# Four stages of a vision network in one block: recurrence, output projection, normalisation and forward transform, images in teams of four

### What does this kernel compute?

```python
def _L2_conv_ref(x, ...):                      # layer 3
    xn = _layernorm(x, ln_g, ln_b)
    xz = jnp.einsum('bhwc,dc->bhwd', xn, w_in).reshape(B, H * W, -1)
    x_inner, z = jnp.split(xz, 2, axis=-1)
    fwd = _bigru(x_inner, ...)                 # 256 steps, both directions
    bwd = jnp.flip(_bigru(jnp.flip(x_inner, 1), ...), 1)
    y = jax.nn.silu(fwd + bwd) * jax.nn.silu(z)
    y = jnp.einsum('bld,cd->blc', y, w_out).reshape(B, H, W, C)   # output projection
    return x + y

def _L3_conv_ref(x, w1, b1, norm1_w, norm1_b, ...):               # layer 4
    residual = x
    xn = _layernorm(x, norm1_w, norm1_b)
    xf = jnp.fft.rfft2(xn, axes=(1, 2), norm='ortho')             # forward transform
    o1 = jnp.einsum('bhwni,hwnio->bhwno', xf, w1c) + b1c
    o1 = jax.lax.complex(jax.nn.relu(o1.real), jax.nn.relu(o1.imag))
    xs = jnp.fft.irfft2(o1, s=(h, w), axes=(1, 2), norm='ortho')
    xm = _layernorm(xs, norm2_w, norm2_b)
    mlp_out = gelu(xm @ mlp_w1 + mlp_b1) @ mlp_w2 + mlp_b2
    return xs + residual + mlp_out
```

### What does the change do?

The projection and the forward transform no longer have blocks of their own. Their programs stand at the end of the recurrence block, and each engine goes on to them when its own part of the recurrence is done; semaphores hold the order.

- TensorE runs three unneeded matmuls on zeros (`keep_clock`) after the last recurrence step, then waits for the last `y_gate` piece. In one loop it multiplies image k by the output weights and image k - 6 by `dft`.
- VectorE, in one loop, adds image k to `x`, normalises image k - 5 and takes the statistics of image k - 1. After every fourth image the statistics of that team's eight tiles are finished (`finish_group_start`, ScalarE's Sqrt, `finish_group_end`).
- The sign flip moves from VectorE to GpSimd.
- The clearing of the padding of `o_freq` moves to the block ahead of the recurrence. Of the weight padding only the small pieces that the recurrence wrote are cleared again.
- SyncE loads the bias once all 16 projections are done, and the block ends when it has landed.
- The transform's banks become 4 and 5, and `dc_shift` gets a buffer of its own.

```diff
@@ -118,6 +118,27 @@
     act.activation(s.tmp[:, 3, :], s.tmp[:, 1, :], ACT.Sqrt).then_inc(dev_ready, 1)
+def finish_group_start(dve, s, tiles, n, base, sem, var_ready):
+    mean_even, mean_odd = s.raw[:, tiles, 1], s.raw[:, tiles, 4]
+    diff, var, quarter = (s.tmp[:, j, tiles] for j in range(3))
+    dve.tensor_tensor(diff, mean_even, mean_odd, ALU.subtract).then_inc(sem, 1)
+    dve.tensor_tensor(s.mean[:, tiles], mean_even, mean_odd, ALU.add).then_inc(sem, 1)
+    dve.tensor_tensor(var, s.raw[:, tiles, 2], s.raw[:, tiles, 5], ALU.add).then_inc(sem, 1)
+    dve.wait_ge(sem, base + 3)
+    dve.scalar_tensor_tensor(quarter, diff, 0.25, diff, ALU.mult, ALU.mult).then_inc(sem, 1)
+    dve.tensor_scalar(var, var, 1.0 / n, LN_EPS, ALU.mult, ALU.add).then_inc(sem, 1)
+    dve.tensor_scalar(s.mean[:, tiles], s.mean[:, tiles], 0.5, None, ALU.mult).then_inc(sem, 1)
+    dve.wait_ge(sem, base + 6)
+    dve.tensor_tensor(var, var, quarter, ALU.add).then_inc(var_ready, 1)
+def finish_group_end(dve, s, tiles, base, sem, dev_ready, group):
+    dve.wait_ge(dev_ready, group + 1)
+    dve.reciprocal(s.rstd[:, tiles], s.tmp[:, 3, tiles]).then_inc(sem, 1)
+    dve.wait_ge(sem, base + 7)
 def build(nc, A):
...
@@ -175,6 +196,7 @@
         mix_w = sb("mix_w", [C, FREQS, 2, BS])
         stats = Stats(sb, "stats")
+        dc_shift = sb("dc_shift", [C, 1])
         x_rows = sb("x_rows", [P, 2, 4 * C])
         rows = [x_rows[:, j, :].rearrange("p (t c) -> p t c", c=C) for j in range(2)]
         h_cols = sb("h_cols", [P, 2, BANK])
@@ -849,6 +871,7 @@
         s_sum, s_var, s_dev = sem("gn_sum"), sem("gn_var"), sem("gn_dev")
+        all_cleared = sem("gn_cleared")
         rows_ready, turned, placed, joined = sem("gn_rows"), sem("gn_turned"), sem("gn_placed"), sem("gn_joined")
         T_BANKS = (bank[0], bank[1], bank[6], bank[7])
         with nc.Block() as block:
@@ -856,7 +879,9 @@
             def _(pool):
                 pool.memset(work[:, :, :], 0.0)
-                pool.memset(scratch[:, :], 0.0)
+                pool.memset(scratch[:, :], 0.0).then_inc(all_cleared, 1)
+                pool.wait_ge(all_cleared, 1)
+                pool.memset(o_freq[C:P, :, :, :], 0.0)
             @block.vector
             def _(dve):
...
@@ -966,6 +991,21 @@
             return m, m % 2, slice(first, first + run), TOK // 2 + run * (k + 1)
         last_slots = [state_slot(TOK + 2 * m + 1) for m in range(4)]
+        out_done, added = sem("go_out"), sem("go_added")
+        OUT_BANK = bank[0:4]
+        s_sum, s_var, s_dev = sem("ft_sum"), sem("ft_var"), sem("ft_dev")
+        rows_ready, spec_done, placed_spec = sem("ft_rows"), sem("ft_spec"), sem("ft_placed")
+        shift_ready, bias_loaded, s_stats = sem("ft_shift"), sem("ft_bias"), sem("ft_stats")
+        SP_BANK = bank[4:6]
+        w_cols = FSTEP * 2 * C
+        full_w = [place.rearrange("p (f o) -> p f o", o=C)
+                  for place in (scratch[:, 0:w_cols], scratch[:, w_cols:2 * w_cols], work[:, 1, 0:w_cols])]
+        spec_step = work[:, 0, 0:3 * FSTEP * PLANES].rearrange("p (j s) -> p j s", j=3)
+        TEAM = 4
+        GROUP_TILES = TEAM * HALVES
+        lag_rows, lag_spec = TEAM + 1, TEAM + 2
+        state_slots = last_slots[-1][0] + 1
         with nc.Block() as block:
             @block.gpsimd
             def _(pool):
@@ -993,6 +1033,15 @@
                 recurrence(pool, step, turns=4)
                 for slot in last_slots:
                     gate_by_state(slot)
+                pool.wait_ge(y_ready, state_slots)
+                pool.wait_ge(gate_state, state_slots)
+                pool.memset(scratch[C:P, 0:512 + 3 * cols_n], 0.0)
+                pool.memset(work[C:P, 1, 0:cols_n], 0.0).then_inc(padding_clear, 1)
+                pool.wait_ge(padding_clear, 10)
+                for i in range(IMAGES):
+                    pool.wait_ge(placed_spec, i + 1)
+                    pool.tensor_scalar(spec[:, :, 0, i], spec[:, :, 2, i], -1.0, None, ALU.mult)
             @block.tensor
             def _(pe):
@@ -1068,6 +1117,36 @@
                 recurrence(pe, step, turns=2 * stride)
+                pe.wait_ge(gate_ready, TOK // 4)
+                pe.wait_ge(loaded["mix"], counts["mix"])
+                keep_clock(pe, bank[7], zeros, 3)
+                pe.wait_ge(y_ready, state_slots)
+                for k in range(IMAGES + lag_spec):
+                    if k < IMAGES:
+                        at_least(pe, added, k - 3)
+                        for h in range(HALVES):
+                            for q in range(2):
+                                op = pe.matmul(OUT_BANK[k % 4][:, h * C:(h + 1) * C], y_gate[:, q, h * P:(h + 1) * P, k],
+                                               gru_out[0:C, q, :], start=(q == 0), stop=(q == 1))
+                        op.then_inc(out_done, 1)
+                    if k >= lag_spec:
+                        i = k - lag_spec
+                        pe.wait_ge(rows_ready, i + 1)
+                        at_least(pe, placed_spec, i - 1)
+                        for h in range(HALVES):
+                            op = pe.matmul(SP_BANK[i % 2][0:C, 0:SPEC], rows[i % 2][:, h, :], dft[:, h, :], start=(h == 0), stop=(h == 1))
+                        op.then_inc(spec_done, 1)
+            @block.sync
+            def _(sp):
+                sp.wait_ge(loaded["mix"], counts["mix"])
+                sp.wait_ge(out_done, IMAGES)
+                parts = CORNERS * 2
+                for r in range(parts):
+                    sp.dma_start(mix_out[r * IMAGES:(r + 1) * IMAGES, :],
+                                 bass.AP(A["mix_b"].tensor, r * mix_out.shape[1], [[0, IMAGES], [1, mix_out.shape[1]]])).then_inc(bias_loaded, 16)
+                sp.wait_ge(bias_loaded, 16 * parts)
             @block.scalar
             def _(act):
                 act.preload_act_table_set("sigmoid_and_others")
@@ -1099,6 +1178,21 @@
                 recurrence(act, step, turns=2 * stride)
                 for slot in last_slots:
                     state_sigmoid(slot)
+                act.preload_act_table(ACT.Sqrt)
+                for k in range(1, IMAGES + lag_spec + 1):
+                    if k <= IMAGES and k % TEAM == 0:
+                        team = k // TEAM - 1
+                        tiles = slice(team * GROUP_TILES, (team + 1) * GROUP_TILES)
+                        act.wait_ge(s_var, team + 1)
+                        act.activation(stats.tmp[:, 3, tiles], stats.tmp[:, 1, tiles], ACT.Sqrt).then_inc(s_dev, 1)
+                    if k > lag_spec:
+                        i = k - lag_spec - 1
+                        act.wait_ge(spec_done, i + 1)
+                        for q in range(2):
+                            op = act.activation(spec[:, :, 1 + q, i], SP_BANK[i % 2][0:C, q * FREQS:(q + 1) * FREQS],
+                                                ACT.Copy, scale=cols[:, F1_G:F1_G + 1])
+                        op.then_inc(placed_spec, 1)
             @block.vector
             def _(dve):
...
@@ -1138,124 +1232,38 @@
                 for slot in [state_slot(TOK - 1)] + last_slots:
                     y_product(slot)
-        out_done, added = sem("go_out"), sem("go_added")
-        OUT_BANK = bank[0:4]
-        with nc.Block() as block:
-            @block.sync
-            def _(sp):
-                sp.wait_ge(loaded["mix"], counts["mix"])
-            @block.tensor
-            def _(pe):
-                for i in range(IMAGES):
-                    at_least(pe, added, i - 3)
-                    for h in range(HALVES):
-                        for q in range(2):
-                            op = pe.matmul(OUT_BANK[i % 4][:, h * C:(h + 1) * C],
-                                           y_gate[:, q, h * P:(h + 1) * P, i],
-                                           gru_out[0:C, q, :], start=(q == 0), stop=(q == 1))
-                    op.then_inc(out_done, 1)
-            @block.vector
...
-            def _(dve):
-                for k in range(IMAGES + 1):
+                dve.tensor_scalar(dc_shift[:, :], cols[:, F1_B:F1_B + 1], float(SIDE), None, ALU.mult).then_inc(shift_ready, 1)
+                for k in range(IMAGES + lag_rows):
                     if k < IMAGES:
                         dve.wait_ge(out_done, k + 1)
                         two = x[:, k * 2:k * 2 + 2, :]
                         dve.tensor_tensor(two, OUT_BANK[k % 4][:, 0:2 * C].rearrange("p (t c) -> p t c", c=C), two, ALU.add)\
                            .then_inc(added, 1)
-                    if k >= 1:
+                    if k >= lag_rows:
+                        i = k - lag_rows
+                        if i % TEAM == 0:
+                            team = i // TEAM
+                            tiles = slice(team * GROUP_TILES, (team + 1) * GROUP_TILES)
+                            finish_group_end(dve, stats, tiles, 7 * team, s_sum, s_dev, team)
+                        at_least(dve, spec_done, i - 1)
```

(147 more changed lines are left out.)

### What does the profiler show before the change?

The page is one execution under the profiler, slowest core; times in us unless marked ns, Lnnn a source line. Parts: engine busy times, 40 slices in busy tenths (PEclk is TensorE's granted clock), DMA queues, the critical chain, the costliest instruction groups (busy, mean ns, idle before and its releaser), DMA issues. The chain is left out here.

```text
span 1132.5 us, 48586 instructions
## 1 busy us (share of the span) xinstructions
PE 1012.8 (89%) x21310; PEld 735.7 (65%) x21310; DVE 631.6 (56%) x2172; ACT 488.9 (43%) x1518; POOL 346.4 (31%) x728
## 2 busy tenths in 40 slices
PE   2999999888888697899999999999999998887898
PEld 0999877566666475666666666666666666854556
DVE  8444563489998635444444444444554545368641
ACT  0122355377777453544444344344444444034253
POOL 7000011278888512111111111233333333124320
PEclk9999999999999898799999999999999999579999
DMA  6500000000000000000000000000000000041101
GB/s 206 136 1 1 1 1 1 2 2 2 2 3 2 1 1 1 3 5 4 5 4 4 5 4 5 4 5 5 4 5 4 4 5 5 1 63 33 33 15 42
DMA packets 13489, 17.87 MB, mean 16 GB/s; under 512 B 8873, under 2 KB 11676, under 8 KB 12926
## 3 DMA queue, kind: packets, MB, share of 16 engines
q1 hardware_dynamic: 12522, 12.49, 4.6%
q10 hardware_dynamic: 756, 2.28, 0.5%
HBM read 11.42 MB, written 1.57 MB: 11 GB/s over the span
## 5 line engine op out<-in xcount | busy, mean ns | idle before, releaser
L1010 PE MATMUL bank<-gru_wx,x_norm_t 128*16 128x96 f32 x4096 | 154.6, 248 | 0.0
L1124 DVE TENSOR_TENSOR scratch<-scratch,bank 128x96 f32<-128x96 f32 x256 | 65.1, 254 | 140.8 <-ACT scratch L1083 139.5
L1083 ACT ACTIVATE scratch<-bank 128x96 f32<-128x96 f32 x256 | 64.3, 251 | 176.4 <-PE bank L1016 176.4
L1016 PE MATMUL bank<-gru_wh,scratch 128*16 128x96 f32 x4096 | 135.9, 250 | 1.2 <-DVE scratch L1131 0.6
L1016 PE MATMUL bank<-gru_wh,work 128*16 128x96 f32 x4096 | 136.1, 249 | 0.2 <-issue 0.2
L1016 PEld LDWEIGHTS bank<-gru_wh,scratch 128*16 128x16 f32 x4096 | 74.5, 95 | 61.9 <-DVE scratch L1131 58.9
L1131 DVE TENSOR_TENSOR scratch<-bank,work 96x64 f32<-96x64 f32 x256 | 56.5, 221 | 95.0 <-PE bank L1062 95.0
L1056 PE MATMUL bank<-pick,scratch 128*32 128x64 f32 x1536 | 80.5, 231 | 27.5 <-DVE scratch L1124 18.2
L1056 PEld LDWEIGHTS bank<-pick,scratch 128*32 128x32 f32 x1536 | 39.3, 108 | 92.4 <-DVE scratch L1124 92.2
L1010 PEld LDWEIGHTS bank<-gru_wx,x_norm_t 128*16 128x16 f32 x4096 | 95.9, 97 | 0.1
L983 POOL COPY arena<-work 96x32 f32<-96x32 f32 x128 | 26.6, 208 | 223.9 <-DVE work L1135 223.9
(11 more groups left out here) (163 smaller groups left out, 2042.9 us busy)
## 6 DMA issues: line engine op xcount, KB each, us to landing
arena<-in_mix_b SPq DMA_DIRECT2D x8, 216.0 KB, 8.9
arena<-arena SPq DMA_DIRECT2D x36, 48.0 KB
arena<-in_x_nat ACTq DMA_DIRECT2D x4, 384.0 KB, 4.9
x<-in_x_win SPq DMA_DIRECT2D x1, 1536.0 KB
out_x<-x SPq DMA_DIRECT2D x8, 192.0 KB, 1.9
mix_w<-in_mix_w SPq DMA_DIRECT2D x1, 1296.0 KB, 11.9
gru_wih<-in_gru_wih SPq DMA_DIRECT2D x2, 432.0 KB
conv_k<-in_conv_k ACTq DMA_DIRECT2D x1, 672.0 KB, 7.5
```

The lines of the kernel that those rows point to most:

```text
L1010: pe.matmul(out[32 * c:32 * c + IMAGES, :], x_norm_t[:, s if c < 2 else TOK - 1 - s, :], gru_wx[:, c, gate * C:(gate + 1) * C], start=True ...
L1016: op = pe.matmul(out[32 * c:32 * c + IMAGES, :], state[:, c, :], gru_wh[:, c, gate * C:(gate + 1) * C], start=start, stop=stop, skip_group ...
L1083: act.activation(reset, R_PS, ACT.Sigmoid).then_inc(factors_ready, 1)
L1124: dve.tensor_tensor(gated, reset, N_PS, ALU.mult).then_inc(gated_ready, 1)
```

### How fast was the old version?

| | |
|---|---|
| median of three runs | 1130.49 us |
| profiled execution | 1134.27 us, span 1132.5 us |
| PE busy, share of the span | 1012.8 us, 89% |
| DVE / ACT / POOL busy | 631.6 / 488.9 / 346.4 us |
| last matmul of the recurrence to the first of the projection | 963.64 to 967.78 us |
| output projection block, TensorE | 967.78 to about 995.9 us |
| forward transform block | 997.2 to about 1024.4 us |

### What was expected?

TensorE's loop, VectorE nearly as busy, then the bias loads were to bound the merged block. Mixer start moves from 1024.6 to 1009, less 1 us for the mixer's clock: about 15 us gained, so 1115.5 us, range 1109 to 1121.

### What happened to the run time?

Run time stayed within half a per cent, up by 0.16%.

The changed kernel takes 1132.97 us (median of 18 runs, 1130.85 to 1134.33) against 1130.93 us for the kernel before (18 runs, 1130.04 to 1132.69). The ratio is 1.0016, with a 95% interval of 1.0009 to 1.0023. The forecast was 1115.5 us.

What follows compares the result with a forecast made beforehand.

Steps and rivals of the forecast that it cites:

- The pace of the projection at full clock: Output projection on TensorE: an image of eight matmul records takes about 0.95 us at full clock.
- The clock: TensorE before the projection: about 2.8 us of zeros matmuls fill its wait almost wholly, giving the projection full clock.
- The bias loads end the block: End of merged block: loads start with the last projection, need about 13 us, and end the block at about 1008.5.
- GpSimd has time for the moved memset: Block ahead of the recurrence: the 4 us memset moved there falls where GpSimd has time.
- The merging itself: Projection and transform in one loop: mixer starts at 1009 instead of 1024.6, a gain of about 15 us.
- The sum: First projection to mixer: last projection done at 995.3, bias loads at about 1008.5, mixer start at 1009.
- The strongest way to a slower kernel: Merged loop: clock stays at 0.50, an image costs 1.74 + 1.92 us, time is 1132; chance of slower 0.03.

### Why was the prediction wrong?

It forecast 1115.5 us, 15 us less, and 1132.97 us were measured, 0.16% more than before (interval of the ratio 1.0009 to 1.0023). The main cause is that the output projection on TensorE did not get faster: an image takes 1.74 us at half clock in the kernel before and 1.77 us at full clock in the changed kernel, where 0.95 us had been forecast. The merged loop, from the first projection to the issue of the bias loads behind the last, took 38.4 us in place of the 27.5 us forecast.

- **The pace of the projection at full clock: wrong, and the largest term.** The step put it at 0.95 us an image, from the mlp's matmul records of the same width, 0.12 us each. Those have weights that lie side by side in memory; the projection's lie 64 bytes apart. With only the weights stored side by side an image took 1.03 us at a granted clock of 1.00, and a turn of the loop, projection and transform of one image, 1.84 us in place of 2.58 us. In the forecast's terms, the six images at the start of the loop took 1.75 us each in place of 1.0, and the ten turns behind them 2.58 us each in place of 2.1: 4.5 + 4.8 = 9.3 of the 10.9 us that the loop is too long. Most of the rest lies in the first transform, which took 2.13 us at half clock, and in the two team boundaries, where a turn took 3.38 us (988.36 to 991.74). The weights side by side alone shortened the loop by 5.6 us, to 32.8; the other 5.3 us stayed. The Trainium skill, page "SBUF — State Buffer", section "Specifications (TRN2)", gives cachelines of 16 bytes and says that each cross to a new line pays a penalty. A step of 64 bytes crosses each time, and the two paces agree with it.
- **The clock: wrong.** The zeros matmuls behind the last recurrence step were to hold 2.4 GHz. They ran at 1.00 until 967.8; after a wait of 1.1 us the projections began, and the granted clock was at 0.50 from about 970.4 to 984. With the weights side by side it fell as well, behind a wait of 1.6 us, so it can fall without slow loads; what makes it fall was not isolated. With strided weights the fall costs the projection almost nothing, since it takes 1.7 us an image at either clock. With weights side by side an image took 1.71 us at half clock and 1.03 us at full clock. So each limit hid the other.
- **The bias loads end the block: right, their length mis-sized.** They were put at 13 us from the first issue, and took 16.7: the eight issues take 3.2 us from first to last, and the slowest landing takes 13.5 us from its issue. The longest landing had been counted from the first issue. The engines were done at 1019.8 and the mixer started at 1024.4. With the loads moved ahead of the projection, into a buffer that the recurrence has done with, the kernel took 1127.84 us, 0.9974 of the kernel before, where the change alone is 1.0016: 4.7 us.
- **GpSimd has time for the moved memset: wrong.** GpSimd had, but VectorE had not. Its first four normalised tiles took 3.59 us in place of 1.05 us behind the memset, and the recurrence started 2.6 us later within its stretch. The prediction had named this slowing for another place, and not looked for it here. With the memset put back behind the recurrence the kernel took 1130.48 us, 0.9998 of the kernel before: 2.0 us.
- **The merging itself: right in direction.** From the first projection to the last sign flip 50.9 us passed (968.92 to 1019.83), against 56.9 us from the first projection to the mixer before. These 6 us were more than given back: 4.6 us in the wait for the bias and 2.6 us by the memset, 7.2 us together.
- **The sum.** The last projection was expected at 995.3, and the bias issue, which follows it, came at 1007.3. Of these 12 us 1.1 are the later first projection and 10.9 a slower loop. The loads add 16.7 - 13 = 3.7. That makes 15.7 us, and in the trace the mixer started at 1024.4 in place of the forecast 1009, 15.4 us late. Between the forecast and the measured median lie 17.5 us, 2 us more. That is the size of the memset's 2.0 us, which this pair of traces hides, as the recurrence happened to take 500.4 us in the one of the changed kernel and 502.9 us in the other, with the same code; that the 2 us are the memset's was not shown.
- **The strongest way to a slower kernel** came out at 1132 us, near the measured time, but by another road: it had the clock at 0.50 through the whole loop and the transform at 1.92 us an image. The clock was back at 1.00 at about 984, and the transform took 1.14 us.

With side-by-side weights, early bias loads and the memset put back, all together, the kernel took 1125.54 us (0.9956 of before). The stretch from the recurrence to the mixer was then 12.5 us shorter than with the change alone, but the new layout cost the recurrence 7.4 us, as each of VectorE's 64 products on it took 402 ns in place of 289. The early loads and the memset account for the ratio by themselves (1.0016 less 0.0042 and 0.0018), so within the noise the layout as a whole gained nothing. Without that cost the time would be about 1118 us, an estimate from these numbers.

Left open is why the clock falls behind the zeros matmuls. The pace of the strided projection at full clock was seen only for the images late in the loop. The recurrence, from its first matmul to its last, took between 499.3 and 502.9 us in single profiled executions although its code was the same; that is more than the measured change, so the loss of 0.16% is read from the medians and from the parts that were undone, not from one pair of traces.

### What carries over to other kernels?

Before a stage at half clock is priced at full clock, look for a second limit at the same height: take the price from a row with the same shape and the same step between weight elements, not the same width alone. When a stage is made shorter, ask what is issued only at its end (here loads that take 16.7 us until the last has landed) and find them a buffer that is free earlier. A memset moved off one path must be checked against VectorE's work in its new place, and a layout that helps the reader must be priced at its writers too.

### What did the runs show of the hardware that was not expected?

- The projection of an image, eight matmul records of 96 columns with 96 x 128 f32 weights, took 1.77 us with 64 bytes between the weights' elements and 1.03 us with elements side by side, at a granted clock of 1.00. At 0.50 it was 1.74 and 1.71 us.
- A wait of 1.1 us of TensorE, right after 2.84 us of zeros matmuls at 1.00, was followed by a granted clock of 0.50 from 1.5 us after the wait's end, though TensorE was busy from there on. In all five kernels with the merged block the clock fell so, 0.8 to 2.2 us after waits of 1.1 us (three) and 1.6 us (two).
- Elementwise f32 products of 96 x 128 whose `y_gate` operand and result step by 1 KB in the innermost dimension took 402 ns against 289 ns on VectorE, and 533 against 451 ns on GpSimd, both against the layout that steps by 4 bytes there.
